# Graph attention on one core: values, one-hots and sums of half a group moved half a group later

## The chip, the cores and the metric

One core of a Trainium2 chip runs the whole program. The metric is the device time of one execution, in microseconds (us); the kernel before takes 6026.61 us, the median of three runs (6013.3 to 6027.99). Engines are named as in the profile: PE is TensorE (PEld its weight loads), DVE VectorE, ACT ScalarE, POOL GpSimd, SP the queue that issues most transfers.

## What is computed

A graph of 6250 nodes (256 features) and 100000 edges, sorted by destination, plus one self loop per node. Two layers of attention over the edges, each followed by a feed-forward block, and at the end a feed-forward block on the half of the nodes with the highest gates. The part that matters here, for each layer:

```
scores = sum_d q[dst] * k[src] * scale        # 8 heads of 32
ex     = exp(scores - max over the edges of dst)
agg    = segment_sum(ex * v[src], dst) / segment_sum(ex, dst)
```

## The kernel before

A node pass writes k and v of every node to memory (q stays in SBUF), then `edge_pass` (line 473) runs over the edges, then `merge_ends` joins what was cut between steps; this happens twice. In `edge_pass` the edges lie in 832 steps of 128 edges. Each step belongs to one block of 128 destination nodes. Eight steps are a group (G = 8, 104 groups per pass), and a group has four pairs of steps (PAIRS = 4).

For one group the work is:

- SP loads the edge indices (L567), the destinations repeated over all partitions (`rel`, L573), the table of the group and three lists of addresses (`load_rest`, L584 to L589), and flags (L608); it stores the end rows of finished groups (`store_ends`, L599).
- POOL gathers the k and v rows of the eight steps, one indirect transfer each (L652), into one of four buffers (LANES = 4). The gathers of group g+4 into the buffer of group g wait for PE's `ends0` of group g (first four steps) and `ends1` (last four) (L651).
- DVE makes the one-hot `spread` of the whole group (L676). PE multiplies it with q, so that q stands beside every edge (`q{m}` for pair m, L780; two PSUM buffers). DVE multiplies q and k (`product{m}`, L694) and sums over each head (`score{m}`, L701).
- The softmax chain: PE turns the scores (`score_t`, L803); DVE takes running maxima in both directions (`up` L716, `top` L723); PE turns them back (`max_t`, L812); DVE subtracts (`below` L728, `maxima` L729); ACT takes the exponential (`weights`, L874).
- The tail of each pair: DVE makes a one-hot of the destinations (`sel{m}`, L737) and weighs v (`value{m}`, L743); PE sums over the edges into a PSUM bank (`sums{j}`, L825, after a small matmul L823 that opens the next bank), and ACT copies each sum into the accumulator (`acc{j}`, L887). After pairs 1 and 3 PE makes the end rows (`ends0`, `ends1`, L836) and ACT copies them (L893). The sums of a pair wait for the ACT copies of the pair before (L818, L820).

All engines run through the same order, written out by hand in `WEAVE` (line 442). In the body of group g, "product" and "score" belong to group g; "up", "top", "weigh" and all four "tail" entries belong to group g-1; "turn" is `score_t` of g. On PE a "product" entry stands for the q matmuls two pairs ahead. So DVE's order in one body is: product0, the spread of g+1, up, score0, top, product1, below and maxima, then tail0, score1, tail1, product2, tail2, score2, product3, tail3, score3. Register loads of addresses (L468) stand in front of the matmuls and copies that use them; ACT loads those of pair m+1 at the start of tail m.

```
442 WEAVE = (("product", 0), ("up", 0), ("score", 0), ("top", 0), ("product", 1), ("weigh", 0), ("tail", 0),
443          ("score", 1), ("tail", 1), ("product", 2), ("tail", 2), ("score", 2), ("product", 3), ("tail", 3),
444          ("score", 3), ("turn", 0))
```

SP's order for group g (line 620) is: indices of g+4, `rel` of g+3 (waits for the spread of g+1), `load_rest` of g+2 (waits for `value3` and ACT's `ends1` copy of g-2, whose slot it overwrites), `store_ends` on every second group, flags of g+1 (waits for `top` of g-1). PE needs the list `regs_q` of g+2 when it loads the addresses of pair 0 of g+2, which it does in the "product 1" entry of body g+1, behind the q matmuls of that entry and ahead of `max_t`.

Of the kernel before, what the change touches and what calls it, by code (L numbers as in the profile page):

```python
# [39 lines left out]
GROUPS = STEPS // G  # L40
# [371 lines left out]
def constants(nc, keep):  # L412

    with Phase(nc) as ctx:
# [17 lines left out]
        def _(dve):  # L432
# [6 lines left out]

WEAVE = (("product", 0), ("up", 0), ("score", 0), ("top", 0), ("product", 1), ("weigh", 0), ("tail", 0),
         ("score", 1), ("tail", 1), ("product", 2), ("tail", 2), ("score", 2), ("product", 3), ("tail", 3),
         ("score", 3), ("turn", 0))
PAIRS = G // 2
QBUFS = 2
LANES = 4
# [25 lines left out]
def edge_pass(nc, layer, dram, keep):  # L473

    with Phase(nc) as ctx:
# [63 lines left out]

        def groups_of(eng, body):  # L540

            body((0, None, 0), first=True)
            body((1, None, 0))
            body((2, None, 0))
            body((3, None, 0))
            with eng.Fori(0, GROUPS // 4 - 2) as k:
                for r in range(4):
                    body((r, k, 1))
            for g in range(GROUPS - 4, GROUPS):
                body((g % 4, None, g // 4), end=g == GROUPS - 1)  # L550

        def number(turn, scale):

# [111 lines left out]
        def _(dve):  # L665
# [19 lines left out]
            def body(turn, first=False, end=False):  # L685
                before = None if first else later(turn, -1)
                for what, m in WEAVE:
                    lane = turn[0] % 2
                    if what == "product":
                        pe_p.wait(dve, turn, f"q{m}")  # L690
                        for j in (2 * m, 2 * m + 1):
                            dve.wait_ge(*fill([s_row[i][j] for i in range(LANES)], LANES, turn))
                        k_rows = kv[:, turn[0], 2 * m:2 * m + 2, 0:D]
                        dve_p.tick(v.tensor_tensor(k_rows, k_rows, psq[m % QBUFS][:, :, :], ALU.mult),  # L694
                                   turn, f"product{m}")
                        if m == 0 and not end:
                            spread_of(later(turn, 1), first)
                    elif what == "score":
                        k_rows = kv[:, turn[0], 2 * m:2 * m + 2, 0:D]
                        dve_p.wait(dve, turn, f"product{m}")  # L700
                        dve_p.tick(v.tensor_reduce(  # L701
                            score[:, lane, 2 * m * H:2 * (m + 1) * H].rearrange("p (j h) -> p j h", h=H),
                            k_rows.rearrange("p j (h d) -> p j h d", h=H), AX.X, ALU.add), turn, f"score{m}")
                    elif what == "up":
                        if not first:
                            scan_up(before)
                    elif not first:
                        rest(before, what, m, is_first(before))

            def scan_up(turn):  # L710
                lane, k, c = turn
# [7 lines left out]
            def rest(turn, what, m, earliest=False):  # L719
                lane = turn[0] % 2  # L720
                if what == "top":
                    dve_p.wait(dve, turn, "up")
                    dve_p.tick(v.tensor_tensor_scan(top[:, ::-1], flags[:, lane, 1, ::-1], up[:, ::-1], -BIG,  # L723
                                                    ALU.add, ALU.max), turn, "top")
                elif what == "weigh":
                    table(turn)
                    pe_p.wait(dve, turn, "max_t")
                    dve_p.tick(v.tensor_tensor(below[:, :], score[:, lane, :], psm, ALU.subtract), turn, "below")  # L728
                    dve_p.tick(v.tensor_tensor(kv[:, turn[0], :, KV + H:ROW], psm.rearrange("p (j h) -> p j h", h=H),  # L729
                                               bc(tab[:, turn[0], :, 1:2], [P, G, H]), ALU.mult),  # L730
                               turn, "maxima")
# [14 lines left out]

            spread_of((0, None, 0), True)
            groups_of(dve, body)
            scan_up((3, None, GROUPS // 4 - 1))
            for what, m in WEAVE:  # L750
                rest((3, None, GROUPS // 4 - 1), what, m)

        @block.tensor
        def _(pe):
# [29 lines left out]
            def body(turn, first=False, end=False):  # L784
                places = {}
                for what, m in WEAVE:

                    owner, pair = (turn, m + QBUFS) if m + QBUFS < PAIRS else (later(turn, 1), m + QBUFS - PAIRS)
                    ahead, next_pair = (turn, pair + 1) if owner == turn and pair + 1 < PAIRS else \
                        (later(turn, 1), (pair + 1) % PAIRS)  # L790
                    if what == "product" and not (end and owner != turn):
                        if m == 0:
                            at = q_at(owner, pair)
                        if m > 0 and not first:
                            places[m] = sums_at(later(turn, -1), m)
                        spread_q(owner, pair, at)
                        if m + 1 < PAIRS and not (end and ahead != turn):
                            at = q_at(ahead, next_pair)
                    elif what == "product" and m > 0 and not first:
                        places[m] = sums_at(later(turn, -1), m)  # L800
                    elif what == "turn":
                        dve_p.wait(pe, turn, f"score{PAIRS - 1}", beside=s_clear)
                        pe_p.tick(t.transpose(pst, score[:, turn[0] % 2, :], keep["ident"][:, :]), turn, "score_t")  # L803
                    elif not first:
                        rest(later(turn, -1), what, m, places, is_first(later(turn, -1)))

            def rest(turn, what, m, places, earliest=False):
                lane = turn[0] % 2
                if what == "top":
                    places[0] = sums_at(turn, 0)  # L810
                    dve_p.wait(pe, turn, "top", beside=s_clear)
                    pe_p.tick(t.transpose(psm, top[:, :], keep["ident"][0:G * H, 0:G * H]), turn, "max_t")  # L812
                elif what == "tail":
# [30 lines left out]
            for what, m in WEAVE:  # L844
                if what != "up":
                    rest((3, None, GROUPS // 4 - 1), what, m, {})

        @block.scalar
        def _(act):
# [14 lines left out]

            def rest(turn, what, m, places, earliest=False):
                lane = turn[0] % 2
                if what == "top":
                    lane_, k, c = turn
                    value = 64 * (c + 1)
                    wait_beside(act, s_clear, s_table[lane_], value if k is None else k * 64 + value)  # L870
                    places[0] = columns_at(turn, 0)
                elif what == "weigh":
                    dve_p.wait(act, turn, "below")
                    act_p.tick(s.activation(kv[:, turn[0], :, KV:KV + H], below[:, :].rearrange("p (j h) -> p j h", h=H),  # L874
                                            ACT.Exp, scale=SCALE), turn, "weights")
                elif what == "tail":
# [19 lines left out]
            def body(turn, first=False, end=False):  # L896
                if not first:
                    places = {}
                    for what, m in WEAVE:
                        rest(later(turn, -1), what, m, places, is_first(later(turn, -1)))  # L900

            groups_of(act, body)
            places = {}
            for what, m in WEAVE:
                rest((3, None, GROUPS // 4 - 1), what, m, places)
# [953 lines left out]
```

How the kernel before makes its waits and increments, by code:

```python
    def wait(self, eng, turn, step, beside=None):  # L103
        if beside is not None:
            wait_beside(eng, beside, self.sems[turn[0]], self.at(turn, step))
        else:
            eng.wait_ge(self.sems[turn[0]], self.at(turn, step))
# [5 lines left out]
    def wait_turn(self, eng, turn, beside=None):  # L113
        lane, k, c = turn
        value = self.base[lane] + c * len(self.steps)
        value = value if k is None else k * len(self.steps) + value
        if beside is not None:
            wait_beside(eng, beside, self.sems[lane], value)
        else:
            eng.wait_ge(self.sems[lane], value)
# [9 lines left out]
def wait_beside(eng, plain, sem, value):  # L131
    if not isinstance(value, int):
        value = eng.to_reg(value)
        eng.wait_ge(plain, 1)
    eng.wait_ge(sem, value)
# [103 lines left out]
        @block.vector  # L242
# [1 line left out]
            def link(ins, name=None):  # L244
                ins.then_inc(s_v, 1)
                count["n"] += 1
                if name:
                    count["at"][name] = count["n"]
                dve.wait_ge(s_v, count["n"])
            v = nc.vector
            v.memset(padi[:, 0, :], 0).then_inc(s_pad, 1)
            v.memset(padi[:, 1, :], PAD_DST).then_inc(s_pad, 1)
            link(v.memset(ones[:, :], 1.0))
            dve.wait_ge(s_iota, 3)
            link(v.tensor_copy(step[:, :], step_i[:, :]))
            link(v.tensor_copy(trow[:, :], trow_i[:, :]))
            link(v.tensor_copy(etrow[:, :], etrow_i[:, :]))
```

## Time and profile before

| what | value |
|---|---|
| median of three runs | 6026.61 us |
| profiled execution | 6009.46 us, its span 6007.7 us |
| PE, DVE, POOL, ACT busy share of the span | 74%, 63%, 29%, 25% |
| mean granted TensorE clock | 0.866 |
| first and last `up` of the first edge pass | 597.3 and 2235.7 us |
| first and last `up` of the second edge pass | 3194.0 and 4879.3 us |

The two edge passes fill some 3390 of the 6008 us. Busy time of PE counts the modelled ends of pipelined matmuls. A granted clock of 1.00 is the full 2.4 GHz, 0.50 is 1.2 GHz. Where the releaser of a wait is called "remote" or "issue", the profile shows no instruction that ended it.

### The profile page before, as it was taken

To read this page: it belongs to the slowest core of one execution; us is meant where nothing else is said; L and a number is where in the kernel's file an instruction comes from. 1 tells how busy PE (TensorE), PEld (TensorE's weight loads), DVE (VectorE), ACT (ScalarE), POOL (GpSimd) and SP (SyncE) were. 2 spreads that over 40 slices of the span, in tenths; PEclk is the share of its full clock that TensorE was granted. 3 is DMA by queue.
4 is the path that set the end of the run, shared out by engine and by line. 5 is a ranking of instruction groups with operands and counts; after the bars stand their busy time and mean duration, and the time that the engine had idled before them with its cause. 6 is when DMAs were issued, how large, how long until landed. Compare 5 with 4: busy or idle time off the path is not lost. (4 is left out here: it accounts for less than half of the span.)

```text
span 6007.7 us, 99009 instructions
## 1 busy us (share of the span) xinstructions
PE 4449.5 (74%) x21698; PEld 2958.3 (49%) x21699; DVE 3754.9 (63%) x10282; ACT 1528.0 (25%) x4157; POOL 1716.4 (29%) x1734
## 2 busy tenths in 40 slices
PE   3665777777777774788885777777777755999995
PEld 1332444444444442666663444444444434888884
DVE  5886666666666664666664666666656654666665
ACT  0110222222222220222221222222222211444442
POOL 1002455545455430000004455444545510000000
PEclk8777888988888885899997888888888876999997
DMA  3113555545555531111115555555545511000001
GB/s 65 57 56 105 149 153 159 156 141 156 154 153 155 152 113 37 43 41 44 44 40 149 152 151 153 153 151 147 160 144 154 157 52 47 21 24 21 24 21 48
DMA packets 350245, 616.00 MB, mean 103 GB/s; under 512 B 109990, under 2 KB 201446, under 8 KB 350022
## 3 DMA queue, kind: packets, MB, share of 16 engines
q0 software_dynamic: 136960, 447.68, 25.4%
q1 hardware_dynamic: 213222, 167.59, 9.9%
q8 instruction: 27, 0.44, 0.0%
q14 instruction: 36, 0.29, 0.0%
HBM read 563.04 MB, written 52.82 MB: 103 GB/s over the span
## 5 line engine op out<-in xcount | busy, mean ns | idle before, releaser
L652 POOL DMA_INDIRECT edge_kv<-kv,edge_idx x1664 | 1671.8, 1005 | 2890.4 <-DMA edge_idx<-step_src 1244.4
L825 PE MATMUL edge_sums<-edge_kv,edge_sel 128*128 128x272 f32 x3328 | 1272.2, 503 | 0.1
L887 ACT COPY acc<-edge_sums x1664 | 642.8, 386 | 1763.8 <-PE edge_sums L825 1162.5
L780 PE MATMUL edge_q<-qc,edge_spread 128*128 x3328 | 988.7, 424 | 95.7 <-issue 81.3
L694 DVE TENSOR_TENSOR edge_kv<-edge_kv,edge_q 128x512 f32<-128x512 f32 x832 | 559.2, 672 | 413.4 <-PE edge_q L780 380.8
L780 PEld LDWEIGHTS edge_q<-qc,edge_spread 128*128 128x128 f32 x3328 | 639.6, 208 | 341.7 <-issue 268.5
L825 PEld LDWEIGHTS edge_sums<-edge_kv,edge_sel 128*128 128x128 f32 x3328 | 586.4, 220 | 186.7 <-issue 76.5
L823 PE MATMUL edge_sums<-edge_zeros 128*128 128x2 bf16 x1664 | 293.7, 176 | 432.0 <-ACT acc L887 183.0
L743 DVE TENSOR_TENSOR edge_kv<-edge_kv 128x512 f32<-128x512 f32 x832 | 567.0, 681 | 0.0
L701 DVE TENSOR_REDUCE edge_score<-edge_kv 128x16 f32<-128x512 f32 x832 | 557.3, 670 | 0.2
L823 PEld LDWEIGHTS edge_sums<-edge_zeros 128*128 128x128 bf16 x1664 | 176.1, 106 | 746.4 <-issue 688.8
L716 DVE TENSOR_TENSOR_SCAN edge_up<-edge_flags,edge_turned 64x128 f32<-64x128 f32 x208 | 85.7, 412 | 717.4 <-PE edge_turned L803 520.3
L737 DVE TENSOR_TENSOR edge_sel<-cols,edge_tab 128x256 f32<-128x256 f32 x832 | 344.1, 414 | 0.0
L836 PE MATMUL edge_end_sums<-edge_kv,edge_tab 128*2 128x272 f32 x3328 | 314.1, 454 | 0.0
L812 PE MATMUL edge_turned<-ident,edge_top 64*128 64x64 f32 x208 | 51.6, 248 | 299.9 <-DVE edge_top L723 200.0
L1541 PE MATMUL middle_ph<-middle_xt,middle_w 128*128 128x128 f32 x1568 | 233.1, 311 | 44.0 <-ACT middle_xt L1612 44.0
L1693 POOL IOTA final_node_i<- 128x49 int32 x1 | 0.2, 172 | 895.1 <-ACTq L71 895.1
L1541 PEld LDWEIGHTS middle_ph<-middle_xt,middle_w 128*128 128x128 f32 x1568 | 219.6, 224 | 55.8 <-ACT middle_xt L1612 55.8
L1565 PE MATMUL first_ph<-first_w_qkv,first_xt 128*128 128x512 f32 (+1 forms) x392 | 201.1, 673 | 44.0 <-ACT first_xt L1612 44.0
L1541 PE MATMUL last_ph<-last_xt,last_w 128*128 128x128 f32 x1568 | 198.7, 281 | 44.0 <-ACT last_xt L1612 44.0
L893 ACT COPY edge_ends<-edge_end_sums 128x272 f32<-128x272 f32 x416 | 160.9, 387 | 227.7 <-PE edge_end_sums L836 167.7
L812 PEld LDWEIGHTS edge_turned<-ident,edge_top 64*128 64x128 f32 x208 | 28.3, 136 | 377.9 <-issue 364.2
(348 smaller groups left out, 5592.6 us busy)
## 6 DMA issues: line engine op xcount, KB each, us to landing
edge_rel<-step_rel SPq DMA_DIRECT2D x208, 256.0 KB
edge_kv<-kv,edge_idx POOLq DMA_INDIRECT x1664
edge_flags<-step_flags SPq DMA_DIRECT2D x416, 32.0 KB
kv<-first_kv_out SPq DMA_DIRECT2D x49, 256.0 KB
kv<-middle_kv_out SPq DMA_DIRECT2D x49, 256.0 KB
end_rows<-edge_ends SPq DMA_DIRECT2D x416, 8.5 KB
h<-first_h SPq DMA_DIRECT2D x49, 128.0 KB
middle_h_in<-h SPq DMA_DIRECT2D x49, 128.0 KB
```

Source lines behind the costliest of these rows:

```text
L652: nc.gpsimd.indirect_dma_start(kv[:, turn[0], j, 0:KV], None, dram["kv"], bass.IndirectOffsetOnAxis(ap=idx[:, turn[0], j:j + 1], axis=0)). ...
L694: dve_p.tick(v.tensor_tensor(k_rows, k_rows, psq[m % QBUFS][:, :, :], ALU.mult), turn, f"product{m}")
L701: dve_p.tick(v.tensor_reduce(score[:, lane, 2 * m * H:2 * (m + 1) * H].rearrange("p (j h) -> p j h", h=H), k_rows.rearrange("p j (h d) -> ...
L737: dve_p.tick(v.tensor_tensor(sel[:, at:at + 2, :], bc(keep["cols"][:, :].unsqueeze(1), [P, 2, P]), bc(tab[:, turn[0], 2 * m:2 * m + 2, 0:1 ...
L743: dve_p.tick(v.tensor_tensor(values, values, bc(kv[:, turn[0], 2 * m:2 * m + 2, KV:KV + H].unsqueeze(3), [P, 2, H, DH]), ALU.mult), turn, ...
L780: mm = t.matmul(psq[m % QBUFS][:, j % 2, :], spread[:, turn[0] % 2, j * P:(j + 1) * P], qc[:, bass.ds(at[j % 2], D)], start=True, stop=True)
L823: t.matmul(psa[:, bass.ds(ahead, 2)], zeros[:, :], zeros[:, 0:2], start=True, stop=True, skip_group_check=True)
L825: pe_p.tick(t.matmul(psa[:, bass.ds(here, QC)], sel[:, j, :], kv[:, turn[0], j, D:ROW], start=False, stop=True, skip_group_check=True), tu ...
L836: mm = t.matmul(pse[32 * q:32 * q + 2, 0:QC], tab[:, turn[0], j, 2:4], kv[:, turn[0], j, D:ROW], start=True, stop=True)
L887: act_p.tick(s.copy(acc[:, bass.ds(at, QC)], psa[:, bass.ds(bank, QC)]), turn, f"acc{j}")
L1541: mm = t.matmul(ph[i][:, c * P:(c + 1) * P], w[:, half, c * P:(c + 1) * P], xt[:, i, half * P:(half + 1) * P], start=(half == 0), stop=(ha ...
L1565: mm = t.matmul(ph[i][:, at:at + n], xt[:, i, half * P:(half + 1) * P], w_qkv[:, half, at:at + n], start=(half == 0), stop=(half == 1))
```

## The change

The tails of a group are split in two halves. Tails 0 and 1 of group g-1 stay in the body of group g, but come after products 2 and 3; tails 2 and 3 become "late" entries and are done in the body after next, so that the body of g holds "late 2" and "late 3" of g-2. Between `up`, `top` and `below` now stand a late pair and one more score. ACT gets an order of its own, in which it no longer loads addresses one pair ahead; PE's address loads move with the tails. SP's and POOL's code is unchanged, but what they wait for (`value3`, `ends1`) comes half a group later. At the end of a pass the last two groups are finished by a written-out order. DVE's order in one body becomes: product0, the spread of g+1, late2 of g-2, score0, up of g-1, product1, top of g-1, late3 of g-2, score1, below and maxima of g-1, product2, tail0 of g-1, score2, product3, tail1 of g-1, score3. No instruction is added or taken away in a group.

```diff
-WEAVE = (("product", 0), ("up", 0), ("score", 0), ("top", 0), ("product", 1), ("weigh", 0), ("tail", 0),
-         ("score", 1), ("tail", 1), ("product", 2), ("tail", 2), ("score", 2), ("product", 3), ("tail", 3),
+WEAVE = (("product", 0), ("late", 2), ("score", 0), ("up", 0), ("product", 1), ("top", 0), ("late", 3),
+         ("score", 1), ("weigh", 0), ("product", 2), ("tail", 0), ("score", 2), ("product", 3), ("tail", 1),
          ("score", 3), ("turn", 0))
+ACT_WEAVE = (("late", 2), ("weigh", 0), ("late", 3), ("tail", 0), ("tail", 1))
...
+        def owner_of(what, turn, begun):
+
+            if what == "late":
+                return later(turn, -2) if begun >= 2 else None
+            return later(turn, -1) if begun >= 1 else None
...
+            def ahead_of(turn, m, places, begun):
+
+                pair = (m + PAIRS // 2) % PAIRS
+                owner = owner_of("late" if m < PAIRS // 2 else "tail", turn, begun)
+                if owner is not None:
+                    places[pair] = sums_at(owner, pair)
...
                         if m == 0:
                             at = q_at(owner, pair)
-                        if m > 0 and not first:
-                            places[m] = sums_at(later(turn, -1), m)
+                        ahead_of(turn, m, places, begun)
                         spread_q(owner, pair, at)
...
                 if what == "top":
-                    places[0] = sums_at(turn, 0)
                     dve_p.wait(pe, turn, "top", beside=s_clear)
...
-                if what == "top":
+                if what == "weigh":
                     lane_, k, c = turn
                     value = 64 * (c + 1)
                     wait_beside(act, s_clear, s_table[lane_], value if k is None else k * 64 + value)
                     places[0] = columns_at(turn, 0)
-                elif what == "weigh":
                     dve_p.wait(act, turn, "below")
...
-                elif what == "tail":
-                    if m + 1 < PAIRS:
-                        places[m + 1] = columns_at(turn, m + 1)
+                elif what in ("tail", "late"):
+                    if m not in places:
+                        places[m] = columns_at(turn, m)
...
             groups_of(dve, body)
-            scan_up((3, None, GROUPS // 4 - 1))
-            for what, m in WEAVE:
-                rest((3, None, GROUPS // 4 - 1), what, m)
+            rest(later(LAST_TURN, -1), "late", 2)
+            scan_up(LAST_TURN)
+            rest(LAST_TURN, "top", 0)
+            rest(later(LAST_TURN, -1), "late", 3)
+            rest(LAST_TURN, "weigh", 0)
+            for m in range(PAIRS):
+                rest(LAST_TURN, "tail", m)
```

## Rows read from the trace of the kernel before

**Rows 1.** The `up` instructions of each pass: count, duration, first and last start.

```profile
L716 DVE TENSOR_TENSOR_SCAN edge_up<-edge_flags,edge_turned x104: 411/412/414, 597.3 to 2235.7; 64x128 f32<-64x128 f32 x104
...
L716 DVE TENSOR_TENSOR_SCAN edge_up<-edge_flags,edge_turned x104: 405/412/414, 3194.0 to 4879.3; 64x128 f32<-64x128 f32 x104
```

**Rows 2.** Busy time by stretch: us, PE, PEld, DVE, ACT, POOL, clock, DMA share, GB/s.

```profile
700.00:2100.00 1400.00, 1078.06 (x5061) 618.00 (x5062) 894.15 (x1831) 357.14 (x961) 697.34 (x696) 0.87 0.53 153
...
2450.00:3150.00 700.00, 572.90 (x3017) 468.11 (x3016) 458.26 (x1695) 184.66 (x592) 0.00 (x0) 0.95 0.13 42
5100.00:5850.00 750.00, 686.50 (x4524) 625.77 (x4523) 454.40 (x1747) 359.81 (x938) 0.00 (x0) 1.00 0.08 23
```

**Rows 3.** Groups of instructions, 700 to 2100 us: busy, mean ns, idle before, releasers.

```profile
L652 POOL DMA_INDIRECT edge_kv<-kv,edge_idx x696 | 697.3, 1002 | 697.0 <-PE edge_end_sums L836 491.2 <-issue 172.2 <-remote 27.6
...
L887 ACT COPY acc<-edge_sums x699 | 270.0, 386 | 723.9 <-PE edge_sums L825 477.3 <-issue 172.0 <-remote 47.2
...
L694 DVE TENSOR_TENSOR edge_kv<-edge_kv,edge_q 128x512 f32<-128x512 f32 x349 | 234.5, 672 | 148.2 <-PE edge_q L780 145.9 <-issue 2.3
...
L716 DVE TENSOR_TENSOR_SCAN edge_up<-edge_flags,edge_turned 64x128 f32<-64x128 f32 x87 | 35.9, 412 | 307.9 <-PE edge_turned L803 215.7 <-remote 83.4 <-issue 8.8
```

**Rows 4.** One group boundary in order of time, 1525 to 1532 us.

```profile
1525.27 0.17 PE L823 MATMUL edge_sums<-edge_zeros 128*128 128x2 bf16 x1
...
1526.42 1.37 POOL L652 DMA_INDIRECT edge_kv<-kv,edge_idx  x1 [0.30 <-issue]
...
1527.52 0.17 PE L823 MATMUL edge_sums<-edge_zeros 128*128 128x2 bf16 x1
...
1529.42 0.30 PE L803 MATMUL edge_turned<-ident,edge_score 128*64 128x128 f32 x1
...
1529.56 1.03 PE L780 MATMUL edge_q<-qc,edge_spread 128*128 x4
1530.25 0.39 ACT L893 COPY edge_ends<-edge_end_sums 128x272 f32<-128x272 f32 x1 [0.76 <-PE edge_end_sums L836]
1530.36 0.41 DVE L716 TENSOR_TENSOR_SCAN edge_up<-edge_flags,edge_turned 64x128 f32<-64x128 f32 x1 [3.39 <-PE edge_turned L803]
...
1531.82 0.24 PE L812 MATMUL edge_turned<-ident,edge_top 64*128 64x64 f32 x1 [1.23 <-issue]
```

**Rows 5.** Busy time by stretch around that boundary and the next (columns as in rows 2).

```profile
1538.00:1544.00 6.00, 5.75 (x20) 3.17 (x21) 1.28 (x4) 1.18 (x4) 1.09 (x2) 0.50 0.06 13
1516.00:1522.00 6.00, 3.13 (x13) 1.61 (x11) 5.19 (x13) 1.29 (x4) 3.64 (x4) 1.00 0.66 203
1524.00:1530.00 6.00, 6.00 (x40) 3.65 (x33) 2.96 (x6) 2.60 (x7) 3.92 (x4) 1.00 0.37 109
```

**Rows 6.** DVE in order of time: the neighbouring `up`, a `sel` and the next product.

```profile
1516.81 0.41 DVE L716 TENSOR_TENSOR_SCAN edge_up<-edge_flags,edge_turned 64x128 f32<-64x128 f32 x1 [3.92 <-PE edge_turned L803]
...
1535.51 0.42 DVE L737 TENSOR_TENSOR edge_sel<-cols,edge_tab 128x256 f32<-128x256 f32 x1
...
1537.04 0.67 DVE L694 TENSOR_TENSOR edge_kv<-edge_kv,edge_q 128x512 f32<-128x512 f32 x1
```

**Rows 7.** SP's queue in order of time, and ACT's address loads (count, ns).

```profile
1530.95 0.24 SPq L584 DMA_DIRECT2D edge_tab<-step_tab  x1
...
1533.20 0.02 SPq L589 DMA_DIRECT2D edge_regs_a<-step_regs_a  x1
...
1540.28 0.39 SPq L567 DMA_DIRECT2D edge_idx<-step_src  x1
...
L468 ACTq TENSOR_LOAD <-edge_regs_a x832: 303/308/521, 560.4 to 4888.2; - x167
```

**Rows 8.** The start of the passes: address lists issued, first q, second `up` of pass two.

```profile
L589 SPq DMA_DIRECT2D edge_regs_a<-step_regs_a x208: 3/157/761, 558.2 to 4841.9; - x104
...
561.22 5.91 PE L780 MATMUL edge_q<-qc,edge_spread 128*128 x16 [3.45 <-DMA edge_regs_a<-step_regs_a]
...
3232.72 0.41 DVE L716 TENSOR_TENSOR_SCAN edge_up<-edge_flags,edge_turned 64x128 f32<-64x128 f32 x1 [2.87 <-issue]
```

More of the change, by code:

```diff
@@ L540, in groups_of @@
         def groups_of(eng, body):
[L542 to L545, printed above, removed]
+            for g in range(4):
+                body((g, None, 0), begun=g)
             with eng.Fori(0, GROUPS // 4 - 2) as k:
@@ L550, in groups_of @@
                 body((g % 4, None, g // 4), end=g == GROUPS - 1)
+        def owner_of(what, turn, begun):
+            if what == "late":
+                return later(turn, -2) if begun >= 2 else None
+            return later(turn, -1) if begun >= 1 else None
+        LAST_TURN = (3, None, GROUPS // 4 - 1)
         def number(turn, scale):
@@ L683, in table, with body @@
                 dve.wait_ge(s_table[lane], value if k is None else k * 64 + value)
-            def body(turn, first=False, end=False):
-                before = None if first else later(turn, -1)
+            def body(turn, begun=4, end=False):
                 for what, m in WEAVE:
                     lane = turn[0] % 2
+                    owner = owner_of(what, turn, begun)
                     if what == "product":
@@ L696, in body @@
                         if m == 0 and not end:
-                            spread_of(later(turn, 1), first)
+                            spread_of(later(turn, 1), begun == 0)
                     elif what == "score":
@@ L704, in body @@
                     elif what == "up":
[L705 to L708, printed above, removed]
+                        if owner is not None:
+                            scan_up(owner)
+                    elif owner is not None:
+                        rest(owner, what, m, is_first(owner))
             def scan_up(turn):
@@ L782, in spread_q, with body @@
                 pe_p.tick(mm, turn, f"q{m}")
-            def body(turn, first=False, end=False):
+            def ahead_of(turn, m, places, begun):
+                pair = (m + PAIRS // 2) % PAIRS
+                owner = owner_of("late" if m < PAIRS // 2 else "tail", turn, begun)
+                if owner is not None:
+                    places[pair] = sums_at(owner, pair)
+            def body(turn, begun=4, end=False):
                 places = {}
@@ L798, in body @@
                             at = q_at(ahead, next_pair)
-                    elif what == "product" and m > 0 and not first:
-                        places[m] = sums_at(later(turn, -1), m)
+                    elif what == "product":
+                        ahead_of(turn, m, places, begun)
                     elif what == "turn":
@@ L803, in body @@
                         pe_p.tick(t.transpose(pst, score[:, turn[0] % 2, :], keep["ident"][:, :]), turn, "score_t")
-                    elif not first:
-                        rest(later(turn, -1), what, m, places, is_first(later(turn, -1)))
+                    elif owner_of(what, turn, begun) is not None:
+                        rest(owner_of(what, turn, begun), what, m, places, is_first(owner_of(what, turn, begun)))
             def rest(turn, what, m, places, earliest=False):
@@ L809, in rest @@
                 if what == "top":
-                    places[0] = sums_at(turn, 0)
                     dve_p.wait(pe, turn, "top", beside=s_clear)
                     pe_p.tick(t.transpose(psm, top[:, :], keep["ident"][0:G * H, 0:G * H]), turn, "max_t")
-                elif what == "tail":
+                elif what in ("tail", "late"):
                     place = places[m] if m in places else sums_at(turn, m)
@@ L843, in _ @@
             groups_of(pe, body)
-            for what, m in WEAVE:
-                if what != "up":
-                    rest((3, None, GROUPS // 4 - 1), what, m, {})
+            rest(later(LAST_TURN, -1), "late", 2, {})
+            rest(LAST_TURN, "top", 0, {})
+            rest(later(LAST_TURN, -1), "late", 3, {})
+            for m in range(PAIRS):
+                rest(LAST_TURN, "tail", m, {})
         @block.scalar
@@ L875, in rest @@
                                             ACT.Exp, scale=SCALE), turn, "weights")
-                elif what == "tail":
-                    if m + 1 < PAIRS:
-                        places[m + 1] = columns_at(turn, m + 1)
+                elif what in ("tail", "late"):
+                    if m not in places:
+                        places[m] = columns_at(turn, m)
                     for j in (2 * m, 2 * m + 1):
@@ L894, in rest, with body @@
                                    turn, f"ends{half}")
[L896 to L900, printed above, removed]
+            def body(turn, begun=4, end=False):
+                places = {}
+                for what, m in ACT_WEAVE:
+                    owner = owner_of(what, turn, begun)
+                    if owner is not None:
+                        rest(owner, what, m, places, is_first(owner))
             groups_of(act, body)
             places = {}
-            for what, m in WEAVE:
-                rest((3, None, GROUPS // 4 - 1), what, m, places)
+            rest(later(LAST_TURN, -1), "late", 2, places)
+            rest(LAST_TURN, "weigh", 0, places)
+            rest(later(LAST_TURN, -1), "late", 3, places)
+            for m in range(2):
+                rest(LAST_TURN, "tail", m, places)
+            for m in range(2, PAIRS):
+                rest(LAST_TURN, "tail", m, {})
             act_p.wait(act, (3, None, GROUPS // 4 - 1), f"acc{G - 1}")
```

## Prediction

> **What bounds the kernel now.** I read the `up` instructions first, since each group has one: 103 intervals per pass, 1638.4 us in the first pass and 1685.3 us in the second [rows 1]. That is 15.9 and 16.4 us a group, 3323.7 us in all; the change touches nothing else. The stretch view then shows whose time it is [rows 2]. From 700 to 2100 us, with 87 groups at 16.09 us, DVE is busy 894.15 us, which is 10.28 us a group, so it idles 5.8 us of each. POOL needs 1.002 us for a gather and 0.30 us to the next (that idle is in [rows 4]), eight times 1.30 = 10.4 us a group; over half of POOL's idle time waits for `ends`, so it has room [rows 3]. The transfers take a share of 0.53, that is 8.5 us a group.
>
> The groups of instructions say where DVE idles: 307.9 us before `up`, 3.5 us a group, mostly for PE's `score_t`, and 148.2 us before products, for q [rows 3]. The time line shows why. When DVE has issued the last score, PE still has sums, `ends1` and only then `score_t` before it, and `up` starts 0.94 us after that matmul, after 3.39 us of idle time [rows 4]. Then the roles change: while DVE walks through the softmax chain, PE has little to do. In the six microseconds around the `up` before, PE is busy 3.13 us and DVE 5.19; in those ahead of the next `up`, PE is busy 6.00 and DVE 2.96 [rows 5]. The two engines work in turns, each full for half the time.
>
> The clock makes it worse. After the thin stretches PE is at 0.50, where the same work takes about twice as long [rows 5]; the mean here is 0.87. In the node passes, where PE is busy 572.90 of 700 us (82%) and 686.50 of 750 (92%), the clock is 0.95 and 1.00 [rows 2].
>
> **PE's own price** has to be read, as it is the next bound. From 1525.27 to the end of a q at 1530.59 PE works without a gap at full clock, on two pairs of sums, two pairs of q, one `ends` and one `score_t` [rows 4, 5]: half a group in 5.32 us. Twice that and 0.24 for `max_t` are 10.88 us a group. The Trainium skill (Perfetto Trace Analysis, Identifying the Most-Contended Engine) would judge TensorE's headroom by the share of weight loads, not by busy matmuls. By that rule PE would need 618.00/87 = 7.1 us a group [rows 2], POOL's 10.4 us would bound, and the sum below would end near 4880 us; the gapless half group speaks against it, as waits that sit between matmuls cost too.
>
> **The change, part by part.** No instruction is added, so the sum is about waits.
>
> *Late tails in the first half.* Between the last score and `up`, DVE before has only product0 and the spread. Now a `sel`, a `value` and score0 stand there too: 1.53 us by the time from a `sel` to the next product [rows 6]. Between `top` and `below` it gets another 1.53 us in place of the 0.6 us of product1, and between `below` and `value0` product2 is added, so `weights` is covered too. On the other side PE gets two pairs of sums and `ends1` (half of its sums) while the chain runs, and has two fewer pairs ahead of `score_t`. Walking one body at full clock with DVE unstalled, product0 at 0: `up` wants to start at 2.8 us, `max_t` finishes at about 5.4 where `below` comes at 5.6; PE finishes `ends0` and `score_t` at 12.6, that is 2.3 us into the next body, ahead of `up` again. So DVE's 10.28 us would stand, but PE's 10.88 us are more: PE runs without gaps and DVE waits some 0.6 us a group. Of the 3.39 us idle in front of `up` next to nothing is left; what is late next is PE itself.
>
> *Clock.* PE busy 10.9 of some 11.5 us is a larger share than in the stretch with 0.95. I take 0.95 and not 1.00, as the passes begin with thin stretches: 10.88/0.95 = 11.5 us a group. Ends: 10.88 (1.00) and 12.5 (0.87, as now).
>
> *ACT's address loads* are no longer made a pair ahead. Three loads of 0.308 us a group could stand in front of copies [rows 7]: between nothing and 0.92 us a group, 192 us in all. I take nothing: ACT idles 723.9 us before 699 copies, one microsecond each, mostly waiting for the sums [rows 3], and the load can run in that wait; a gain is not possible, as the loads remain. PE's loads move with its tails, as many as before, and run while queued matmuls fill the array: nothing, between a gain of nothing and the same 0.92 us.
>
> *ACT's late copies* queue behind `weights` of the next group, and PE's tail0 waits for `acc7`. In the walk `weights` ends 0.5 us after `below`, the two copies 1.0 us later, while PE still has `ends1` and q ahead: nothing.
>
> *POOL.* The second half of a buffer comes free half a group later, some 6 us. The gathers of g+4 then start near the middle of body g+2 and are used in the middle of body g+4, two bodies later: covered by 23 us against 10.4 us of gathers. If that cover were gone, DVE would wait for rows.
>
> *SP.* `load_rest` of g+2 is released half a group later, and PE wants its list in body g+1. From ACT's `ends1` copy to the last of the four transfers 2.95 us pass [rows 4, 7]. How long it takes to land is bounded by the start of the pass, where q starts 3.0 us after that transfer [rows 8]; nothing is the other end; I take 3.0. Then `max_t`, the sums and `ends1` of the next group follow: 2.73 us from sums to copy [rows 4]. So the loop is 2.95 + 3.0 + 0.3 + 2.73 = 9.0 us, under 11.5: nothing, with 2.5 us to spare. The other SP transfers (stores, flags, `rel`) keep a whole group in hand.
>
> *Ends of the passes.* Two more tails remain at each end: between nothing and 5 us each; 5 in all.
>
> **The sum.** The first interval of pass two is a start and stays, 3232.72 - 3194.0 = 38.7 us [rows 1, 8]. The other 205 at 11.5 us are 2357.5, with it 2396.2 us, against 3323.7: 927.5 saved, 5 given back. From the profiled 6009.5 us this leaves 5087; the median of the runs lies 17 us above the profiled run, so **5104 us**.
>
> **Rivals.**
> *The clock stays at 0.87* (0.16). For it: waits between the engines remain, and each thin stretch costs. Against it: the thin stretches are the chain's, and PE gets work there. 12.5 us a group: saved 717, 5309 us.
>
> *Gathers slow down as DVE fills up* (0.06). A gather beside the spread took 1.37 us [rows 4]; if all eight did, with 0.30 each, 13.4 us a group, saved 533: 5494 us. Against it: the mean is 1.002, so few are touched, and the spreads don't grow in number. The Trainium skill (SBUF — State Buffer, two separate sides) says that DVE in its two-port modes locks GpSimd out of a shared port, so gathers can't write their descriptors; the stretched gather agrees, the other DVE instructions beside unstretched ones don't show it.
>
> *Nothing is gained* (0.04): a new wait takes the place of `score_t`, say `acc7` behind `weights`; 16 us a group stay.
>
> *SP becomes the loop: slower* (0.08). A round with stores takes SP 9.33 us from one table to the next indices [rows 7]. If it is still in that round when ends1 is copied, PE waits for it in every other group at least; in the worst case 9.0 + 9.3 = 18.3 us a group: 3790 us against 3324, so 6498 us. It decides once SP's delay passes the 2.5 us to spare, and makes the kernel slower once the loop passes 16.1 us. Against it: two rounds are at most 18.7 us, and two groups at 11.5 us are 23.
>
> **How the numbers follow.** The forecast has 0.66, from 10.88 to about 12.2 us a group. The range runs from 4950 (10.88 us gives 4977, a little less if gaps fall away) to 5450 us (13.2 us a group: the clock rival with half of ACT's loads). Faster 0.88 = 0.66 + 0.16 + 0.06; same, within 0.3% (about what can be told from no change), 0.04; slower 0.08.
>
> **What would show it.** Right: `up` every 11 to 12 us; little idle before `up`, what remains of DVE's idle time before products or `below`, released by PE; PE busy over 90% of the edge stretch at a clock of 0.95 or more; POOL's waits for `ends` nearly gone. Wrong: a clock at 0.87, gathers at a mean well over 1.0 us, PE's q waiting for the address lists, ACT's `weights` or copies ending PE's waits, or a group still near 16 us.

## The result and the profile after

The changed kernel takes 5571.85 us, the median of ten runs (5547.34 to 5601.47), against 6015.91 us for the kernel before in the same series (5966.1 to 6027.99): a ratio of 0.9271, 95% interval 0.9244 to 0.9298. It is faster, by 444 us, where the forecast of 5104 us meant 923 (6026.61 - 5104).

The `up` instructions, by pass (count, shortest, median and longest ns, first and last start), answer to [rows 1]:

```profile
L723 DVE TENSOR_TENSOR_SCAN edge_up<-edge_flags,edge_turned x104: 399/412/414, 594.8 to 2043.0; 64x128 f32<-64x128 f32 x104
...
L723 DVE TENSOR_TENSOR_SCAN edge_up<-edge_flags,edge_turned x104: 401/412/414, 2999.9 to 4454.1; 64x128 f32<-64x128 f32 x104
```

Over 103 intervals that is 14.06 and 14.12 us a group, where 15.91 and 16.36 stood; 11.5 was forecast. Of the 206 intervals 65 are under 11 us; the others reach 20, and the start of pass two takes 32. The stretch from 700 to 1900 us (columns as in [rows 2]) has PE at 82% and its clock at 0.91:

```profile
700.00:1900.00 1200.00, 979.91 (x4941) 588.78 (x4940) 874.46 (x1789) 343.50 (x937) 730.09 (x680) 0.91 0.62 174
```

The groups of instructions of that stretch (as in [rows 3]) show where the engines idle now:

```profile
L659 POOL DMA_INDIRECT edge_kv<-kv,edge_idx x680 | 730.5, 1074 | 472.3 <-issue 172.5 <-PE edge_end_sums L852 145.6 <-remote 119.6
...
L904 ACT COPY acc<-edge_sums x682 | 263.0, 386 | 612.1 <-PE edge_sums L841 225.1 <-remote 176.7 <-issue 146.9
...
L701 DVE TENSOR_TENSOR edge_kv<-edge_kv,edge_q 128x512 f32<-128x512 f32 x340 | 228.2, 671 | 35.8 <-PE edge_q L791 28.8 <-remote 6.4 <-issue 0.3
...
L839 PE MATMUL edge_sums<-edge_zeros 128*128 128x2 bf16 x682 | 118.7, 174 | 180.3 <-ACT acc L904 128.8 <-issue 50.0
...
L723 DVE TENSOR_TENSOR_SCAN edge_up<-edge_flags,edge_turned 64x128 f32<-64x128 f32 x85 | 34.9, 411 | 174.4 <-PE edge_turned L820 108.5 <-remote 49.7 <-issue 16.0
...
L735 DVE TENSOR_TENSOR edge_below<-edge_score,edge_turned 128x64 f32<-128x64 f32 x85 | 18.4, 217 | 114.9 <-remote 91.4 <-PE edge_turned L828 16.5 <-issue 6.7
```

The idle time before `up` fell from 3.5 to 2.05 us a group (174.4/85), and the products wait hardly at all. But `below` waits 114.9 us, 91.4 of it "remote": no instruction ended when the wait did. PE waits 128.8 us for ACT's copies, and the copies in turn wait 176.7 us for something "remote". One such place in order of time (start, duration, engine, idle time before it and releaser):

```profile
1198.94 0.70 PE L841 MATMUL edge_sums<-edge_kv,edge_sel 128*128 128x272 f32 x2
...
1201.69 0.27 PE L828 MATMUL edge_turned<-ident,edge_top 64*128 64x64 f32 x1
1202.87 0.95 POOL L659 DMA_INDIRECT edge_kv<-kv,edge_idx  x1 [0.30 <-issue]
...
1204.12 0.95 POOL L659 DMA_INDIRECT edge_kv<-kv,edge_idx  x1 [0.30 <-issue]
...
1206.83 0.90 ACT L904 COPY acc<-edge_sums  x2 [7.04 <-remote]
1206.89 0.22 DVE L735 TENSOR_TENSOR edge_below<-edge_score,edge_turned 128x64 f32<-128x64 f32 x1 [4.55 <-remote]
...
1207.96 0.18 PE L839 MATMUL edge_sums<-edge_zeros 128*128 128x2 bf16 x1 [6.00 <-ACT acc L904]
```

PE has finished the sums by 1199.7 and `max_t` at 1201.96. ACT, which wants the sums, and DVE, which wants `max_t`, start only at 1206.8 and 1206.9, together, 1.8 us after the end of the last of eight gathers that follow each other from 1194.7 on. PE then waits for ACT. The stretch view shows what that does to the clock:

```profile
1199.00:1202.00 3.00, 1.98 (x9) 1.03 (x7) 2.49 (x6) 0.39 (x1) 2.22 (x3) 1.00 0.71 186
1202.00:1205.00 3.00, 0.00 (x0) 0.00 (x0) 0.35 (x1) 0.00 (x0) 2.39 (x3) 0.84 0.80 199
1205.00:1208.00 3.00, 0.04 (x1) 0.04 (x1) 1.11 (x4) 1.00 (x3) 0.07 (x1) 0.50 0.69 219
1208.00:1211.00 3.00, 3.00 (x14) 1.37 (x14) 3.00 (x7) 0.76 (x3) 0.00 (x0) 0.50 0.06 21
```

PE stands idle, the clock falls from 1.00 to 0.50 (2.4 to 1.2 GHz), and the next matmuls run at the low level. I counted every pair of a sums matmul (its last record) and its copy, start to start: 332 of 1664 pairs are over 1.5 us apart, against 124 in the kernel before. DVE's signals are not touched: where ACT stood idle, `weights` started 0.23 to 0.26 us after `below` in each of 184 cases.

The trace also records the updates of the semaphores, by which an engine signals that a step is done. From 700 to 1900 us it holds 1038 of PE's 1364 updates, and 304 of these come over 1 us after the end of PE's last instruction for that semaphore, the longest 7.5 us. Of DVE's 1789 updates 974 are recorded, of ACT's 937 554, and none comes over 12 ns after such an end. At the place above `max_t` ended at 1201.96, and its update stands at 1206.80. So it is PE's signal that is late there, and not ACT or DVE that wakes late.

The kernel before had the same thing, and I had taken it for start-up: at the head of its first pass, in the time line,

```profile
567.95 1.13 PE L780 MATMUL edge_q<-qc,edge_spread 128*128 x4 [0.82 <-issue]
...
572.08 0.95 POOL L652 DMA_INDIRECT edge_kv<-kv,edge_idx  x1 [0.30 <-issue]
...
573.34 0.69 DVE L694 TENSOR_TENSOR edge_kv<-edge_kv,edge_q 128x512 f32<-128x512 f32 x1 [4.91 <-remote]
```

a product starts 4.3 us after its q has ended, amid 32 gathers in a row.

### The profile page after: what moved, and what is told of

Same layout as the page of the kernel before. It is cut to its first block and busy times, and to the rows that moved or that the text cites. A ratio compares the mean times of both kernels' runs of the same rounds, so it can differ in the third digit from the quotient of the medians.

```text
span 5581.9 us, 99057 instructions
## 1 busy us (share of the span) xinstructions
PE 4268.9 (76%) x21698; PEld 2924.3 (52%) x21699; DVE 3757.3 (67%) x10282; ACT 1516.0 (27%) x4157; POOL 1829.0 (33%) x1734
## 5 line engine op out<-in xcount | busy, mean ns | idle before, releaser
L659 POOL DMA_INDIRECT edge_kv<-kv,edge_idx x1664 | 1784.5, 1072 | 2378.1 <-DMA edge_idx<-step_src 1245.0
L841 PE MATMUL edge_sums<-edge_kv,edge_sel 128*128 128x272 f32 x3328 | 1173.5, 471 | 0.1
L791 PE MATMUL edge_q<-qc,edge_spread 128*128 x3328 | 970.3, 418 | 172.8 <-issue 104.4
L841 PEld LDWEIGHTS edge_sums<-edge_kv,edge_sel 128*128 128x128 f32 x3328 | 549.1, 207 | 176.5 <-issue 46.7
L852 PE MATMUL edge_end_sums<-edge_kv,edge_tab 128*2 128x272 f32 x3328 | 288.3, 420 | 0.0
L735 DVE TENSOR_TENSOR edge_below<-edge_score,edge_turned 128x64 f32<-128x64 f32 x208 | 45.1, 217 | 292.9 <-remote 235.7
L1564 PEld LDWEIGHTS last_ph<-last_xt,last_w 128*128 128x128 f32 x1568 | 185.0, 194 | 55.8 <-ACT last_xt L1635 55.8
```

The source lines that it names most:

```text
L659: nc.gpsimd.indirect_dma_start(kv[:, turn[0], j, 0:KV], None, dram["kv"], bass.IndirectOffsetOnAxis(ap=idx[:, turn[0], j:j + 1], axis=0)). ...
L791: mm = t.matmul(psq[m % QBUFS][:, j % 2, :], spread[:, turn[0] % 2, j * P:(j + 1) * P], qc[:, bass.ds(at[j % 2], D)], start=True, stop=True)
L841: pe_p.tick(t.matmul(psa[:, bass.ds(here, QC)], sel[:, j, :], kv[:, turn[0], j, D:ROW], start=False, stop=True, skip_group_check=True), tu ...
L852: mm = t.matmul(pse[32 * q:32 * q + 2, 0:QC], tab[:, turn[0], j, 2:4], kv[:, turn[0], j, D:ROW], start=True, stop=True)
L1564: mm = t.matmul(ph[i][:, c * P:(c + 1) * P], w[:, half, c * P:(c + 1) * P], xt[:, i, half * P:(half + 1) * P], start=(half == 0), stop=(ha ...
```

## The experiments

The theory: while POOL issues gathers one behind the other, what PE signals arrives late (A). The rivals: SP's transfers do it (B), or nothing is held, and the engines' order and the clock cost the time (C). All edits are to the changed kernel unless said. "`up` every" gives the mean interval of the first and the second pass; "late" the pairs of sums and copy over 1.5 us apart, of 1664. Each total is of one execution, the one profiled; the runs named below and not in the table were timed four to six times.

| run | total us | `up` every, us | late |
|---|---|---|---|
| before (profiled) | 6009 | 15.91, 16.36 | 124 |
| changed (profiled) | 5584 | 14.06, 14.12 | 332 |
| no_gathers | 4803 | 10.41, 10.27 | 2 |
| before_no_gathers | 5324 | 12.83, 12.81 | 0 |
| half_bytes | 5522 | 13.76, 13.83 | 372 |
| rows64 | 5556 | 13.99, 13.90 | 328 |
| ordered_rows | 5569 | 14.05, 13.94 | 363 |
| pool_plain | 4818 | 10.31, 10.34 | 0 |
| sp_plain | 4796 | 10.22, 10.24 | 0 |
| busy_pool | 4804 | 10.34, 10.34 | 0 |
| mixed | 4986 | 11.16, 11.23 | 190 |
| no_loads | 5478 | 13.61, 13.46 | 322 |
| silent_sp | 5647 | 13.18, 13.36 | 341 |
| paced | 5577 | 13.97, 14.15 | 464 |

**Without gathers: no_gathers and before_no_gathers.**

```
-            with pool.Fori(0, GROUPS // 4 - 1) as k:
-                for r in range(4):
-                    rows((r, k, 1))
...
-                            dve.wait_ge(*fill([s_row[i][j] for i in range(LANES)], LANES, turn))
+                            dve.wait_ge(s_row[turn[0]][j], 16)
```

> Leaves out the gathers of all groups but the first four of each pass (POOL is idle in the loop; DVE multiplies the rows that are there, into a scratch tile); all else, the list and flag transfers of SP too, stays. Theory A (PE's completion signals are held up while POOL issues gathers back to back): the holds of over 1.5 us between a sums matmul and ACT's copy vanish, PE runs without gaps, up every 10.9 to 11.5 us, some 4950 to 5050 us. Rival B (SP's bursts of transfers hold the signals up): the holds stay, up every 13 to 14 us, 5400 to 5570 us. Rival C (nothing is held, the engines' own order and the clock cost the time): up every 13 to 14 us, clock still under 0.9.

> The kernel before, without the gathers of all groups but the first four of each pass, as in no_gathers. If the change's own gain is the forecast one and the gathers take part of it back, the order of before still makes the engines take turns: up every 13 to 14.5 us, 5350 to 5650 us, so that the change is worth 2.6 to 4 us a group without gathers, near the forecast 4.4, against the 2.0 measured with them. If gathers held before up as much as after: up every 11 to 12 us, under 5150 us, and the forecast's walk was wrong about what DVE and PE wait for.

The changed kernel then runs at its own pace, better than the walk and theory A's 4950 to 5050 us said. Its stretch from 650 to 1550 us, and the groups for `up` and `below`:

```profile
650.00:1550.00 900.00, 899.98 (x5127) 565.16 (x5125) 893.83 (x1855) 363.64 (x971) 0.00 (x0) 1.00 0.15 36
```

```profile
L726 DVE TENSOR_TENSOR_SCAN edge_up<-edge_flags,edge_turned 64x128 f32<-64x128 f32 x89 | 35.8, 402 | 0.0
...
L738 DVE TENSOR_TENSOR edge_below<-edge_score,edge_turned 128x64 f32<-128x64 f32 x88 | 19.3, 219 | 6.2 <-PE edge_turned L831 6.1
```

PE is shown busy all the time at full clock, DVE 99% of it, and DVE waits for next to nothing. All 1414 updates of PE's semaphores are recorded here, and none comes over 45 ns after its matmul's end. The kernel before, in the same stretch and the same group:

```profile
650.00:1550.00 900.00, 764.23 (x4119) 450.95 (x4118) 720.59 (x1493) 291.64 (x782) 0.00 (x0) 1.00 0.11 29
```

```profile
L719 DVE TENSOR_TENSOR_SCAN edge_up<-edge_flags,edge_turned 64x128 f32<-64x128 f32 x71 | 29.2, 412 | 179.4 <-PE edge_turned L806 179.4
```

Here 2.5 us a group are left in front of `up` (179.4/71), all released by PE, and that is what the change removes: 12.8 against 10.3 us. So the order alone is worth 2.4 to 2.5 us a group, and gathers cost 3.1 and 3.6 us a group before and 3.7 and 3.9 after. C falls. Of before_no_gathers' two readings neither was fully right: its 12.8 us lie below the 13 to 14.5 of the first, and the change's 2.4 to 2.5 below that reading's 2.6 to 4.

**What of a gather: half_bytes, rows64, ordered_rows, sp_plain, pool_plain, busy_pool.**

```
+                        kv[:, turn[0], j, 0:KV if first else D], ...            (half_bytes)
+                    n = P if first else P // 2                                   (rows64)
+                        kv[0:n, turn[0], j, 0:KV], None, dram["kv"],
...
+                        ... ap=order[:, turn[0] * G + j:turn[0] * G + j + 1]     (ordered_rows)
+                    sp.dma_start(kv[:, turn[0], j, 0:KV], dram["kv"][j * P:(j + 1) * P, :])    (sp_plain)
+                    pool.dma_start(kv[:, turn[0], j, 0:KV], dram["kv"][j * P:(j + 1) * P, :])  (pool_plain)
+                    pool_p.tick(nc.gpsimd.memset(scrap[:, :], 0.0), turn, f"fill{j}")          (busy_pool, with it)
```

> Gathers fetch only the keys, 1 KB a row in place of 2 KB, so the values of all groups but the first four are left out; as many gathers and rows as before. Theory A1 (it is the issuing of gathers, their descriptors, that holds PE's signals up): as after, 5500 to 5600 us, holds as often. Theory A2 (it is the bytes under way): holds at most a third as often, up every 11 to 12.5 us, 5000 to 5300 us. Rival C: as after.

> Gathers of the fifth group on fetch 64 of 128 rows, so half the edges' rows are left out; as many gather instructions. If the hold goes with the descriptors that POOL writes: half as much time lost, up every 11.5 to 12.5 us, and a gather shorter than 0.95 us. If it goes with the instruction: as in the changed kernel, 13.5 to 14.2 us.

> The same indexed gathers, but of rows 0 to 4095 in order, so that 128 neighbouring rows come with one gather: the edges' own rows are left out. If the scattered addresses in DRAM were the cause: up every 10.4 to 11.5 us. If the indexed instruction is the cause: as in the changed kernel, 13.5 to 14.2 us a group, 5450 to 5600 us.

> The rows of all groups come by plain transfers that SP issues (fixed rows in place of the indexed ones, as many bytes and completion signals), and POOL issues nothing: the indexed lookup is left out. Theory A1 (POOL's issuing of gathers holds PE's signals up): the holds vanish, up every 10.4 to 11.5 us, 4800 to 5030 us, unless SP's longer queue makes PE wait for its address lists, which the waits would show. Theory A2 in its other form (the transfers' completion signals crowd PE's out): holds as in the changed kernel, 5400 us or more.

> From the fifth group on the rows come by plain transfers that POOL issues at the gathers' places (fixed rows, so the indexed lookup is left out). Theory A1a (any transfer whose descriptors POOL makes holds PE's signals up): holds as in the changed kernel, 5450 to 5650 us. Theory A1b (only indexed gathers, which also read their offsets, do it): no holds, 4800 to 5030 us.

> As pool_plain (plain transfers of fixed rows from the fifth group on), with a clearing of a scratch tile by POOL ahead of each transfer, so that POOL is about as busy as with gathers. If POOL's being busy holds PE's signals up: up every 12.5 us or more. If only the indexed gather does: 10.2 to 10.6 us, unless POOL itself becomes the bound, which its idle time would show.

Half the bytes (a DMA share of 0.37 in place of 0.62), half the rows and neighbouring rows change at most 0.3 us of a loss of 3.7 to 3.9 us a group. Plain transfers remove the loss entirely, from SP and from POOL, with as many bytes as the gathers. The stretch of pool_plain from 650 to 1550 us has nearly the PE and DVE of no_gathers, beside POOL's transfers:

```profile
650.00:1550.00 900.00, 898.43 (x5107) 563.94 (x5107) 891.14 (x1849) 361.95 (x969) 375.14 (x705) 1.00 0.74 241
```

The trace has these transfers in the same DMA queue as the gathers (q0, software_dynamic), with as many packets each: 56355 for 705 transfers, against 40548 for 508 gathers in the same stretch of the changed kernel. In busy_pool POOL's groups from 800 to 1600 us are

```profile
L672 POOL DMA_DIRECT2D edge_kv<-kv x626 | 356.0, 569 | 13.0 <-issue 11.3 <-PE edge_end_sums L863 1.6
L666 POOL MEMSET edge_scrap<- 128x512 f32 x626 | 337.9, 540 | 143.7 <-PE edge_end_sums L863 143.5
```

so POOL is fuller than with gathers: the two overlap in part and fill 726.28 us from 650 to 1550, 81%, against 730.09 of 1200 us, 61%, in the changed kernel. PE is busy 899.98 of those 900 us. It is the indexed gather, as an instruction, and neither POOL's being busy nor what the gather moves nor the queue it uses.

**How the loss grows: mixed, paced, dve_paced.**

```
+                    if first or j < HALF:                                        (mixed)
+                        nc.gpsimd.indirect_dma_start(
...
+                    else:
+                        pool.dma_start(kv[:, turn[0], j, 0:KV], dram["kv"][j * P:(j + 1) * P, :]).then_inc(s_row[lane][j], 16)
...
+                        n, step = PACE[j]                                        (paced: a q, sums, max_t or ends each)
+                        pe_p.wait(pool, later(turn, n), step, beside=s_clear)
...
+                    if not first and j % 2 == 0:                                 (dve_paced)
+                        dve_p.wait(pool, later(turn, -2), f"product{j // 2}", beside=s_clear)
```

> The first four steps of each group are gathered by index, the last four come by plain transfers of fixed rows from POOL (from the fifth group on, their own rows are left out). Loss in proportion to the number of indexed gathers: up every 12.2 us, half of the 3.8 us lost. Loss that sets in with long runs only: 10.3 to 11 us.

> Computes everything. Each gather waits for another step of PE (a q, a pair of sums, max_t or ends), so that eight gathers are spread over a group in place of two runs of four. Theory A: runs of gathers of over three become rare, holds at most half as often, up every 11.5 to 13 us, 5050 to 5350 us. Rivals B and C: as after or slower, 5550 us or more, since the gathers only start later.

> Computes everything. Gathers go in pairs, each pair behind another product of DVE two groups ahead (signals of DVE, which were not late in the trace), and POOL waits for ends once for four gathers. If short runs with gaps spare PE's signals: up every 12 to 13.5 us, 5150 to 5450 us. If the loss goes with the number of gathers, however spread: within 1% of the changed kernel, 5500 to 5630 us.

With half of the gathers indexed the loss is 0.9 us, a quarter of the 3.8, between the two readings written down; with this one step in between, it grew faster than their number. PE's updates are then late by 2.1 us at most (700 to 1600 us), in place of 7.5. How many pairs are late does not measure the loss: paced has 464 at the same 14 us. Both ways of spreading all eight failed: paced stays at 14 us, and dve_paced measured 0.9339 (0.9307 to 0.937), no gain over the change. Eight gathers at 1.3 us fill 10.4 us of a group, so there is little room to spread them in.

**SP and the signals: no_loads, silent_sp, fewer_signals, lean_sp, lean_pool, lean_both.**

```
                 if wait:
+                    return                        (no_loads: idx, rel, flags; silent_sp: all lists, stores at the end)
...
+                    pe_p.tick(mm, turn, f"sums{2 * m + 1}")                      (fewer_signals: one for a pair)
...
-                    for j in range(G):
-                        wait_beside(sp, s_clear, *fill([s_row[i][j] ...], LANES, before))
+                    dve_p.wait(sp, before, f"product{PAIRS - 1}", beside=s_clear)                (lean_sp)
+                sp.dma_start(regs[:, slot, :], dram["regs"][bass.ds(number(turn, 1), 1), :])     (in place of three)
...
-                    if not first:
+                    if not first and j % HALF == 0:                              (lean_pool)
                         pe_p.wait(pool, later(turn, -LANES), f"ends{j // HALF}", beside=s_clear)
```

> Leaves out the transfers of row indices, rel and flags after the first groups (four of SP's ten transfers a group; the first groups' lists are used again and again); lists of addresses, end rows and gathers stay. Rival B: the holds become at most half as often, up every 11 to 12.5 us, 5000 to 5300 us. Theory A: holds as often as in the changed kernel, 5450 to 5600 us.

> SP issues nothing while the groups run: the lists of the first four groups (indices, rel, flags, addresses) serve all groups, and the end rows are stored after the last group; all gathers stay. The total holds a cleared acc and late stores, so the interval of up is what counts. Theory A3 (a gather alone holds PE's signals up): up every 13 us or more. Theory B2 (it takes SP's instructions and gathers together, both using one path): the holds vanish, up every 10.5 to 11.5 us. In between: both count.

> Computes everything. PE signals each pair of sums once in place of twice (12 signals a group in place of 16), and ACT's copies wait for the pair. If PE's signals wait for a path that passes only so many beside gathers, fewer signals are late less often: 1 to 4% less than the changed kernel, 5350 to 5520 us. If what counts is only how long POOL's runs last: within 1% of the changed kernel, 5520 to 5630 us, as the first copy of a pair also starts some 0.5 us later.

> Computes everything. SP waits once in place of eight times before it loads the indices, and the three lists of addresses of a group come in one transfer, so some 40% of SP's instructions in a group go. Theory B2: each instruction of SP takes part in the hold, so 1 to 3% less than the changed kernel, 5400 to 5520 us. Theory A3: within 1%, 5520 to 5620 us.

> Computes everything. POOL waits for ends once for four gathers in place of each time; the gathers then follow each other faster. If denser runs hold more: 1 to 3% slower than the changed kernel, 5620 to 5740 us. If the waits themselves take part in the hold: 1 to 3% faster, 5400 to 5520 us. Neither: within 1%.

> Computes everything. lean_sp and lean_pool together. If SP's and POOL's own instructions take part in the hold: 1 to 2% under changed_again of the same call. If only the number and density of indexed gathers counts: within 1% of it.

> Computes everything: the changed kernel itself, for comparison on the same chip. 5540 to 5610 us, 0.92 to 0.93 of the kernel before.

With SP silent 13.2 to 13.4 us a group stay, 0.8 to 0.9 less than the change (its total is longer: from the last `up` of pass one to the first of pass two, where the stores now stand, it takes 1082 us in place of 957): SP takes a part, and B alone falls. SP suffers from gathers too: between 700 and 1700 us 121 of the 1064 register and move instructions that it began inside runs of gathers took over 0.2 us, up to 1.4, against none of 1852 in no_gathers. Fewer signals did not help: 0.9381 (0.9337 to 0.9425), if anything slower than the change; that each first copy of a pair starts later may be why, which no run shows by itself. lean_sp (0.9247, 0.9194 to 0.9299) and lean_pool (0.9225, 0.9166 to 0.9284) can't be told from the change. Both together can: lean_both took 5504.21 us (5497.37 to 5508.84), changed_again 5560.0 us (5542.92 to 5573.89) on the same chip; the ratios to the kernel before are 0.9207 (0.9174 to 0.9239) and 0.9306 (0.927 to 0.9342). lean_both takes 1.0% less time, the best version with every row gathered.

## Why the prediction was right and wrong

*What bounds the kernel* is the step that failed. I read all of DVE's 5.8 idle us a group as the engines taking turns, since the time line around one boundary showed that. before_no_gathers shows that 2.5 us of it is the turns; the rest came with the gathers, beside which PE's signals arrive late, as "remote 83.4" before `up` [rows 3] had hinted. The sum had no term for that: it took gathers as 10.4 us of POOL's own time, with room to spare. So of the signs of being right `up` every 11 to 12 us, PE over 90% busy and a clock of 0.95 all failed, and of the signs of being wrong ACT's copies ending PE's waits came true (128.8 us).

The sums agree: the 206 intervals were forecast at 2396 us, took 2129 without gathers and 2902 with them. The engines' own price was thus 267 us too high and the gathers' 773 us were missing, and 773 - 267 = 506 us is the difference between forecast and measured intervals. That the two errors partly cancel is luck. Gathers had cost the kernel before 683 us (3324 - 2641), so 90 us of the change's 512 were given back.

*PE's own price* of 10.88 us was also wrong, and PE was not the next bound. The doubled half group counts the group's one `score_t` twice, and PE's busy time is no fixed price: for the same work at a clock of 1.00 it is 10.8 us a group in before_no_gathers (764.23/71) and 10.2 in no_gathers (899.98/88). There DVE sets the pace with its 10.2 us (893.83/88, 99% of the stretch), near the 10.28 of the prediction; the 0.6 us a group that it was to wait for PE are 0.07 (6.1/88). Whether PE had room left is not shown. The Trainium skill (Perfetto Trace Analysis, Identifying the Most-Contended Engine) judges TensorE's headroom by its share of the peak work and by the share of weight loads, and not by busy matmuls. In no_gathers weight loads fill 565 of 900 us; no run here tests what that leaves.

*The walk of one body* had the order right: `up` waits 0.0 us and `below` 6.2 us in 88 groups, as soon as no signal is held. *The clock* was taken at 0.95: it is 1.00 without gathers and 0.91 with them, where PE's pauses remain.

*The terms taken as nothing* held without indexed gathers: ACT's address loads, the late copies behind `weights` and SP's loop leave DVE busy 99% in no_gathers, and so does POOL's later start in pool_plain, where the rows do come. *POOL's waits for ends* were to vanish nearly; 145.6 us remain of some 421 for as long a stretch (491.2 x 1200/1400, [rows 3]).

*Rivals.* No wait for address lists stands among PE's, so SP's loop did not become the bound, and something was gained. The clock staying at 0.87 named a result of the loss, not its cause: without gathers the same order of work runs at 1.00. "Gathers slow down as DVE fills up" gave 5494 us, near the measured time, by another mechanism: the gather's mean rose only from 1.002 to 1.074 us. The Trainium skill (SBUF — State Buffer, SBUF: two separate sides) speaks of GpSimd kept from writing descriptors while DVE runs a two-port operation. The trace shows PE's signals late instead, and plain transfers from POOL beside a DVE that is 99% busy took 0.54 us each and cost nothing.

*Left open:* by what path an indexed gather holds PE's signals and SP's instructions, and why DVE's pass. PE's ends are modelled, so the trace can't tell a late signal from a late last write of PE. The runs say which instruction does it, not how.

## What to carry to other kernels

Before idle time is put down to the order of the work, look for waits that no instruction's end explains ("remote"), and ask what another engine was doing until then. To find what an order is worth, run both orders with the suspected stream left out, or replaced by plain transfers: that gives the engines' own pace in one run each. Do not read that pace off PE's busy time; look for the engine that no longer waits. Where indexed gathers fill most of POOL's time, as here, count them as a cost to TensorE's consumers. Leaving POOL and SP fewer other instructions beside them gave 1.0% here.

## What the runs showed of the hardware

- Beside indexed gathers in runs, recorded updates of PE's semaphores come up to 7.5 us after the modelled end of the matmul (304 of 1038 over 1 us), while none of 974 of DVE's and 554 of ACT's comes over 12 ns after its end. At the place shown the late ones reach ACT and DVE together, 1.8 us after the run's last gather.
- SP's own register and move instructions slow down too: 121 of 1064 over 0.2 us inside runs of gathers, none of 1852 without gathers.
- An indexed gather takes POOL about as long for 64 rows (median 900 ns) as for 128 (946), and for half the bytes (949).
- A plain transfer of as many bytes, issued by POOL through the same queue, takes it 0.54 us, and no pair of sums and copy is late beside it (0 of 1664).
